# Attention and a mixture of experts on one core: the experts' weights spread by DMA from a scratch row

## The chip, the core and the metric

The kernel runs on one core of a Trainium2 chip. The core has TensorE (PE, matrix products and transposes into PSUM), VectorE (DVE), ScalarE (ACT), GpSimd (POOL) and SyncE (SP, which here only issues DMAs), each with its own queue of instructions that it works through in order. They meet at semaphores. Sixteen DMA engines move data between device memory and SBUF, for whichever engine issued the transfer. The metric is the device time in microseconds (us); smaller is better.

## The reference

The input is 128 sequences of 64 tokens with 128 features, in float32. First, cross attention with 16 heads of 8 features is added; then a mixture of 8 experts, of which each token uses 4:

```python
x = x + xattn(layernorm(x), ctx, ctx, Wq, Wk, Wv)      # relu on q, k, v; softmax; 16 heads
t = layernorm(x)
w = softmax(t @ router_w)                              # [tokens, 8]
w, idx = top_k(w, 4);  w = w / sum(w)
h = gelu(t @ up_w[e])                                  # 128 -> 512, for each expert e
x = x + sum over chosen e of  w[e] * (h @ down_w[e])   # 512 -> 128
```

## The kernel before

The 8192 tokens are cut into 16 groups of 512. All experts are computed for all tokens, and the result of each is multiplied by its weight, which is zero for the four that a token does not use. Features stand on the 128 partitions and tokens along them, so the weight of expert e is a row of 512 numbers that has to stand on all 128 partitions (`wb`) before it can be multiplied with the expert's output.

The order of work is written out by hand. `by_group` runs three stages beside each other: the experts of group g, the `back` of group g+1 (scores, softmax, attention, second layer norm, routing) and the `front` of group g+2 (loads, first layer norm, keys, queries, values). A group has 32 slots (`U`), one for each quarter (`CH` = 4) of each expert's hidden layer. In each slot every engine does its part of `experts`, then of `front` and `back`, as far as the slot has one. Steps 0 to 13 have all three stages, step 14 has no front, step 15 has the experts alone, and `drain` follows.

In slot s of `experts`:
- PE makes the up product of unit s (`p_u`, three passes of 512 columns, L841 to L843) and the down product of unit s - 3 (`LAG`), which adds four units in `p_y`.
- ACT makes GELU into `h_full` (L565) and, in even slots, `h_hi` (L570), the rounded part. DVE makes `h_hi` in the other slots (L815). `h_lo`, the rest, is made by DVE (L818) or, in the slots of `POOL_LOW` (0 to 7 and 9, 10, 11, then odd slots up to 23 but 19), by POOL (L487).
- Each fourth slot an expert is finished, weighed by DVE (`prod`, L793) and added by POOL (`acc`, L477).

How a weight comes onto all partitions, before: DVE splits the weights of routing into a rounded part and a rest (`w_round`, `w_split`, L778 to L781). PE turns them at slot 2 (L1023), ACT copies them to `wT`. At slots 1, 5, 9, ... PE multiplies `wT` by a mask `pick` (L992), which writes the weight row of one expert onto all 128 partitions, into the half of `p_y` that is not being filled. One slot later ACT copies it to `wb` (L549), and one slot after that, at slots 3, 7, 11, ..., DVE weighs. POOL adds at slots 0, 4, 12, 16, ....

Slots of the other stages that matter: first layer norm at slots 4 (`var_eps`; `rstd` on POOL, L443) and 5 (`xn`, L637), turned by PE at slot 7 (L847); the key pieces are moved by SP from slot 11, the query pieces and the next inputs from slot 13 (L325, L353, L357, L394); exponentials on ACT at slot 12 (L531), their turns at slots 13 to 16 (L931). The second layer norm has slots 18 and 19, its rows are turned at slot 22. The router's logits come at slot 25 (L744), their powers on POOL at slots 25, 26, 27 and 29 (L467), the choice of experts on DVE at slot 31 (`w_sel`, L767). Routing starts at slot 24.

Of the kernel before, what the change touches and what calls it, by code (L numbers as in the profile page):

```python
# [18 lines left out]
def build(nc, x, ctx_in, wq, wk, wv, router_w, up_w, down_w, out):  # L19
# [63 lines left out]
    with ExitStack() as stack:  # L83
# [21 lines left out]
        pick = sb("pick", [P, E, P], F32R)  # L105
# [34 lines left out]
        wT = sb("wT", [P, TOK], F32R)  # L140
# [13 lines left out]
        w_round = sb("w_round", [P, PAIRS, E], F32R)  # L154
        w_split = sb("w_split", [P, PAIRS, 2, E])
# [6 lines left out]
        wb = sb("wb", [P, TOK])  # L162
# [30 lines left out]
        pick_ready = sem("pick_ready")  # L193
# [59 lines left out]
        def f32(ap):  # L253
            return ap.bitcast(F32)
# [88 lines left out]
        def _(sp):  # L343
# [72 lines left out]
        def _(pool):  # L416
            sel = raw_pick().rearrange("p (e m) -> p e m", e=E)
            nc.gpsimd.memset(ident[:], 0.0).then_inc(pool_const, 1)
            nc.gpsimd.memset(earlier[:], 1.0).then_inc(pool_const, 1)
# [10 lines left out]

            nc.gpsimd.affine_select(out=sel, in_=sel, compare_op=ALU.not_equal, fill=1.0, base=0,
                                    pattern=[[-1, E], [0, P]], channel_multiplier=1).then_inc(pool_const, 1)
            pool.wait_ge(pool_const, 7)
            nc.gpsimd.affine_select(out=sel, in_=sel, compare_op=ALU.not_equal, fill=1.0, base=-E,
                                    pattern=[[-1, E], [0, P]], channel_multiplier=1).then_inc(pool_const, 1)

# [625 lines left out]
```

## Time and profile before

| | |
|---|---|
| three runs | 1221.6 us median (1216.95 to 1224.4) |
| profiled execution | 1222.19 us |
| its span, first to last instruction | 1220.4 us |
| mean granted clock of PE | 0.986 |
| moved by DMA | 55.95 MB, nearly all by SP's queue |
| chain of work that ended last | PE 47%, DVE 26%, POOL 9%, issue 8% |

The profile is of one execution. Its busy shares say which engine could be the bound; the waits of an engine say where it is not its own bound. A wait is put down to what released it. The slots of a group can be found in a timeline by the order of their tiles.

### The profile page before, as it was taken

To read this page: it belongs to the slowest core of one execution; us is meant where nothing else is said; L and a number is where in the kernel's file an instruction comes from. 1 tells how busy PE (TensorE), PEld (TensorE's weight loads), DVE (VectorE), ACT (ScalarE), POOL (GpSimd) and SP (SyncE) were. 2 spreads that over 40 slices of the span, in tenths; PEclk is the share of its full clock that TensorE was granted. 3 is DMA by queue.
4 is the path that set the end of the run, shared out by engine and by line. 5 is a ranking of instruction groups with operands and counts; after the bars stand their busy time and mean duration, and the time that the engine had idled before them with its cause. 6 is when DMAs were issued, how large, how long until landed. Compare 5 with 4: busy or idle time off the path is not lost.

```text
span 1220.4 us, 18709 instructions
## 1 busy us (share of the span) xinstructions
PE 1113.3 (91%) x5987; PEld 913.3 (75%) x5987; DVE 963.8 (79%) x1945; ACT 691.0 (57%) x1109; POOL 696.3 (57%) x550
## 2 busy tenths in 40 slices
PE   3366999999999999999999999999999999999997
PEld 2365877878787777878777787877778787877875
DVE  6546797887979788797978879797887979788776
ACT  3023666565566656556665655666565566656564
POOL 4005475664747566474756647475664747565684
PEclk9977999999999999999999999999999999999999
DMA  7454522607053360705336170523417052330000
GB/s 200 56 58 38 71 26 42 64 14 84 8 67 38 42 64 15 91 1 67 38 42 63 15 90 1 78 28 43 63 15 79 12 70 35 50 38 10 1 9 9
DMA packets 132911, 55.95 MB, mean 46 GB/s; under 512 B 86224, under 2 KB 131664, under 8 KB 132816
## 3 DMA queue, kind: packets, MB, share of 16 engines
q1 hardware_dynamic: 132432, 54.23, 34.4%
q0 software_dynamic: 384, 0.53, 0.4%
q8 instruction: 50, 0.82, 0.3%
q14 instruction: 45, 0.37, 0.1%
HBM read 12.78 MB, written 4.19 MB: 14 GB/s over the span
## 4 chain that ended last, share of the span: by engine, by line
PE 47%; DVE 26%; POOL 9%; issue 8%; SPq 5%; ACT 2%; DMA 1%; DVEq 0%; POOLq 0%; ACTq 0%
PE p_m L949 8%; POOL h_lo L487 6%; DVE h_lo L818 6%; PE p_u L841 5%; PE p_y L841 4%; PE p_s L931 4%; PE p_u L843 4%; PE p_u L842 4%; SPq L325 4%; PE p_y L843 4%; PE p_y L842 4%; DVE prod L793 3%; DVE row_max L712 3%; DVE h_hi L815 3%; DVE xn L637 2%
## 5 line engine op out<-in xcount | busy, mean ns | idle before, releaser
L487 POOL TENSOR_TENSOR h_lo<-h_full,h_hi 128x512 fp32r<-128x512 f32 x256 | 342.1, 1341 | 315.4 <-DVE h_hi L815 302.0
L565 ACT ACTIVATE h_full<-p_u 128x512 f32<-128x512 f32 x512 | 306.8, 599 | 326.8 <-PE p_u L843 314.2
L818 DVE TENSOR_TENSOR h_lo<-h_full,h_hi 128x512 fp32r<-128x512 f32 x256 | 240.7, 946 | 51.0 <-ACT h_hi L570 47.5
L841 PE MATMUL p_u<-x_hi,up_hi 128*128 128x512 f32 x512 | 217.1, 424 | 0.0
L841 PE MATMUL p_y<-h_hi,dn_hi 128*128 128x512 f32 x512 | 205.3, 401 | 11.4 <-DVE h_lo L818 10.0
L843 PE MATMUL p_u<-x_hi,up_lo 128*128 128x512 f32 x512 | 202.5, 396 | 0.0
L842 PE MATMUL p_u<-x_lo,up_hi 128*128 128x512 f32 x512 | 201.8, 394 | 0.0
L843 PE MATMUL p_y<-h_hi,dn_lo 128*128 128x512 f32 x512 | 201.8, 394 | 0.0
L842 PE MATMUL p_y<-h_lo,dn_hi 128*128 128x512 f32 x512 | 201.0, 392 | 0.0
L815 DVE CAST h_hi<-h_full 128x512 fp32r<-128x512 f32 x272 | 131.3, 487 | 25.9 <-ACT h_full L565 23.8
L570 ACT ACTIVATE h_hi<-p_u 128x512 fp32r<-128x512 f32 x240 | 142.6, 594 | 0.0
L477 POOL TENSOR_TENSOR acc<-acc,prod 128x512 f32<-128x512 f32 x96 | 136.3, 1420 | 9.3 <-DVE prod L793 9.3
L467 POOL TENSOR_TENSOR expert_p<-e_base,logits 128x8 f32<-128x8 f32 x64 | 117.6, 1855 | 35.3 <-DVE logits L744 35.3
L841 PEld LDWEIGHTS p_y<-h_hi,dn_hi 128*128 128x128 f32 x512 | 96.0, 188 | 45.7 <-issue 24.1
L949 PEld LDWEIGHTS p_m<-v_rows,probsT 128*128 128x128 f32 x1024 | 122.1, 194 | 4.0 <-issue 2.7
L949 PE MATMUL p_m<-v_rows,probsT 128*128 128x36 f32 x1024 | 122.5, 288 | 2.2 <-DVE att L702 2.2
L843 PEld LDWEIGHTS p_y<-h_hi,dn_lo 128*128 128x128 f32 x512 | 96.1, 188 | 23.5
L843 PEld LDWEIGHTS p_u<-x_hi,up_lo 128*128 128x128 f32 x512 | 96.4, 188 | 22.6
L842 PEld LDWEIGHTS p_y<-h_lo,dn_hi 128*128 128x128 f32 x512 | 96.2, 188 | 21.0
L841 PEld LDWEIGHTS p_u<-x_hi,up_hi 128*128 128x128 f32 x512 | 97.3, 190 | 13.9
L842 PEld LDWEIGHTS p_u<-x_lo,up_hi 128*128 128x128 f32 x512 | 97.4, 190 | 13.6
L915 PEld LDWEIGHTS p_s<-k_rows,q_rows 128*128 128x128 f32 x496 | 63.8, 198 | 53.2 <-issue 28.9
(131 smaller groups left out, 1616.9 us busy)
## 6 DMA issues: line engine op xcount, KB each, us to landing
k_rows<-k_hi SPq DMA_DIRECT2D x128, 64.0 KB
k_rows<-k_lo SPq DMA_DIRECT2D x128, 64.0 KB
q_rows<-q_hi SPq DMA_DIRECT2D x124, 64.0 KB
q_rows<-q_lo SPq DMA_DIRECT2D x124, 64.0 KB
c_in<-in_ctx_dram SPq DMA_DIRECT2D x16, 256.0 KB, 7.8
x_in<-in_x_dram SPq DMA_DIRECT2D x16, 256.0 KB, 8.1
v_rows<-v_sb SPq DMA_DIRECT2D x64, 64.0 KB, 5.0
out_dram<-c_in SPq DMA_DIRECT2D x16, 256.0 KB, 7.8
```

Source lines behind the costliest of these rows:

```text
L467: nc.gpsimd.tensor_tensor(expert_p[:, r, :], e_base[:], logits[:, r, :], ALU.pow).then_inc(powers, 1)
L477: nc.gpsimd.tensor_tensor(acc[:], acc[:] if e >= 2 else prod[:, 0, :], prod[:, e % 2, :], ALU.add).then_inc(acc_ready, 1)
L487: nc.gpsimd.tensor_tensor(h_lo[:, slot % NH, :], h_full[:, slot % NH, :], f32(h_hi[:, slot % NH, :]), ALU.subtract).then_inc(h_lo_pool, 1)
L565: nc.scalar.activation(h_full[:, slot % NH, :], p_u[:, slot % 2, :], ACT.Gelu_apprx_tanh).then_inc(h_full_ready, 1)
L570: nc.scalar.activation(h_hi[:, slot % NH, :], p_u[:, slot % 2, :], ACT.Gelu_apprx_tanh).then_inc(h_hi_act, 1)
L815: nc.vector.tensor_copy(h_hi[:, slot % NH, :], h_full[:, slot % NH, :]).then_inc(h_hi_dve, 1)
L818: nc.vector.tensor_tensor(h_lo[:, slot % NH, :], h_full[:, slot % NH, :], f32(h_hi[:, slot % NH, :]), ALU.subtract).then_inc(h_lo_dve, 1)
L841: nc.tensor.matmul(out, lhs_hi, rhs_hi, start=start, stop=False)
L842: nc.tensor.matmul(out, lhs_hi, rhs_lo, start=False, stop=False)
L843: return nc.tensor.matmul(out, lhs_lo, rhs_hi, start=False, stop=stop)
L915: mm = nc.tensor.matmul(pair_bank(g, r)[:, j // 4, j % 4 * S * SEQ:(j % 4 + 1) * S * SEQ], q_rows[:, j, r, :], k_rows[:, j, :, r, :], star ...
L949: mm = nc.tensor.matmul(p_m[:, t * w:(t + 1) * w], probsT[:, r % 2, t, :], vr[:, :, :, t], start=True, stop=True)
```

## The change

The weight row is no longer made by PE and ACT. DVE leaves the weights unsplit (`w_norm`); PE turns them as before, ACT copies 8 rows to `wT`. At slot 4, SP writes them to a scratch tensor in device memory (`w_dram`), waits for that, and loads the rows of experts 0 and 1, each onto 128 partitions. The rows of experts 2 to 7 are loaded by DMAs that ACT issues at slots 11, 15, ..., 31, each after a wait for the product that frees its half of `wb`, which now has two halves. The weighted products come two slots later (slots 9, 17, 21, 25, 29, and 1 and 5 of the next group), that of expert 1 at slot 12; POOL's additions come two slots later too. The down products wait for the product that frees their half of `p_y`. The masks and `pick` are gone.

```diff
-            def spread_weight(g, e):                      # PE
-                if e == 0:
-                    pe.wait_ge(wT_ready, g + 1)
-                if e or begun(g):
-                    pe.wait_ge(prod_ready, E * g + e)
-                nc.tensor.matmul(p_y[:, (e + 1) % 2, :], pick[:, e, :], wT[:], start=True, stop=True).then_inc(wb_made, 1)
...
-            def spread_weight(g, e):                      # ACT
-                act.wait_ge(wb_made, E * g + e + 1)
-                if e or begun(g):
-                    act.wait_ge(prod_ready, E * g + e)
-                nc.scalar.copy(wb[:], p_y[:, (e + 1) % 2, :]).then_inc(wb_ready, 1)
+            def spread_weight(g, odd, e):                 # ACT
+                act.wait_ge(prod_ready, E * g + e - 1)
+                act.dma_start(wb[:, e % 2, :], w_dram[odd, e:e + 1, :].broadcast_to([P, TOK])).then_inc(wb_loaded[e % 2], 16)
             def experts(g, odd, slot):
-                if slot % CH == 2:
-                    if slot > CH:
-                        spread_weight(g, slot // CH - 1)
-                    elif begun(g):
-                        spread_weight(g - 1, E - 1)
+                if slot % CH == 3 and slot // CH >= 2:
+                    spread_weight(g, odd, slot // CH)
...
+            def spread_weight(g, odd, e):                 # SP
+                if begun(g):
+                    sp.wait_ge(prod_ready, E * g + e - 1)
+                sp.dma_start(wb[:, e % 2, :], w_dram[odd, e:e + 1, :].broadcast_to([P, TOK])).then_inc(wb_loaded[e % 2], 16)
             def experts(g, odd, slot):
+                if slot == W_TURN + 2:
+                    sp.wait_ge(wT_ready, g + 1)
+                    sp.dma_start(w_dram[odd], wT[:]).then_inc(w_stored, 16)
+                    sp.wait_ge(w_stored, 16 * (g + 1))
+                    spread_weight(g, odd, 0)
+                    spread_weight(g, odd, 1)
...
             def experts(g, odd, slot):                    # POOL
-                if slot in (0, CH) and begun(g):
+                if slot in (2, CH + 2) and begun(g):
                     add(g - 1, E - 2 + slot // CH)
-                if slot % CH == 0 and slot // CH >= 3:
+                if slot % CH == 2 and slot // CH >= 3:
                     add(g, slot // CH - 2)
...
             def experts(g, odd, slot):                    # DVE
-                if slot % CH == 3:
-                    if slot > CH:
-                        weigh(g, slot // CH - 1)
+                if slot == EXP:
+                    weigh(g, 1)
+                elif slot % CH == 1 and slot != EXP + 1:
+                    if slot > 2 * CH:
+                        weigh(g, slot // CH - 2)
                     elif not first:
-                        weigh(g - 1, E - 1)
+                        weigh(g - 1, E - 2 + slot // CH)
...
-                    nc.vector.tensor_copy(w_round[:], w_norm[:]).then_inc(round_done, 1)
-                    nc.vector.tensor_copy(w_split[:, :, 0, :], f32(w_round[:]))
-                    nc.vector.tensor_tensor(w_split[:, :, 1, :], w_norm[:], f32(w_round[:]), ALU.subtract).then_inc(weights_ready, 1)
...
             def down(g, unit):                            # PE
-                if c == 0 and (e or begun(g)):
-                    pe.wait_ge(wb_ready, E * g + e)
+                if c == 0 and (e >= 2 or begun(g)):
+                    pe.wait_ge(prod_ready, E * g + e - 1)
```

The order on DVE around slot 19, before (from `h_lo` of slot 18; `stats` and `var_eps` belong to the second layer norm, `xn` is its result):

```order
L818 TENSOR_TENSOR h_lo<-h_full,h_hi 128x512
L624 BN_STATS stats<-x 128x6 x4
L627 MEMSET var_eps 128x4
L629 BN_AGGR mean_var<-stats 128x2 x4
L632 TENSOR_SCALAR var_eps<-mean_var 128x4
L793 TENSOR_TENSOR prod<-p_y,wb 128x512
L815 CAST h_hi<-h_full 128x512
L818 TENSOR_TENSOR h_lo<-h_full,h_hi 128x512
L637 TENSOR_SCALAR xn<-x,mean_var,rstd 128x128 x4
L818 TENSOR_TENSOR h_lo<-h_full,h_hi 128x512
```

and changed:

```order
L800 TENSOR_TENSOR h_lo<-h_full,h_hi 128x512
L609 BN_STATS stats<-x 128x6 x4
L612 MEMSET var_eps 128x4
L614 BN_AGGR mean_var<-stats 128x2 x4
L617 TENSOR_SCALAR var_eps<-mean_var 128x4
L797 CAST h_hi<-h_full 128x512
L800 TENSOR_TENSOR h_lo<-h_full,h_hi 128x512
L622 TENSOR_SCALAR xn<-x,mean_var,rstd 128x128 x4
L800 TENSOR_TENSOR h_lo<-h_full,h_hi 128x512
L773 TENSOR_TENSOR prod<-p_y,wb 128x512
```

The weighted product has moved from before slot 19 to behind `xn` and the `h_lo` of slot 20.

The order on POOL from slot 24 to slot 4 of the next group, before (`expert_p` are the powers of routing, `rstd` is of the first layer norm):

```order
L477 TENSOR_TENSOR acc<-acc,prod 128x512
L467 TENSOR_TENSOR expert_p<-e_base,logits 128x8 x3
L477 TENSOR_TENSOR acc<-acc,prod 128x512
L467 TENSOR_TENSOR expert_p<-e_base,logits 128x8
L477 TENSOR_TENSOR acc<-acc,prod 128x512
L487 TENSOR_TENSOR h_lo<-h_full,h_hi 128x512 x4
L477 TENSOR_TENSOR acc<-acc,prod 128x512
L487 TENSOR_TENSOR h_lo<-h_full,h_hi 128x512
L443 TENSOR_TENSOR rstd<-var_eps,minus_half 128x4
```

and changed, from slot 25:

```order
L463 TENSOR_TENSOR expert_p<-e_base,logits 128x8
L473 TENSOR_TENSOR acc<-acc,prod 128x512
L463 TENSOR_TENSOR expert_p<-e_base,logits 128x8 x3
L473 TENSOR_TENSOR acc<-acc,prod 128x512
L483 TENSOR_TENSOR h_lo<-h_full,h_hi 128x512 x2
L473 TENSOR_TENSOR acc<-acc,prod 128x512
L483 TENSOR_TENSOR h_lo<-h_full,h_hi 128x512 x3
L439 TENSOR_TENSOR rstd<-var_eps,minus_half 128x4
```

Between the first power and the last there is one addition as before; the addition that stood ahead of the powers now stands among them, and that of slot 4 has gone behind `rstd`.

## Rows read from the trace of the kernel before

**Rows 1.** The page's busy time: us, share of the span, instructions of each engine.

```profile
PE 1113.3 (91%) x5987; PEld 913.3 (75%) x5987; DVE 963.8 (79%) x1945; ACT 691.0 (57%) x1109; POOL 696.3 (57%) x550
```

**Rows 2.** Busy time by stretch (instructions), clock, DMA share, GB/s: one group; slots 29 to 7.

```profile
602.40:673.51 71.11, 68.40 (x376) 56.14 (x376) 58.55 (x121) 42.68 (x70) 42.73 (x33) 1.00 0.42 45
665.00:690.00 25.00, 22.93 (x115) 17.82 (x115) 23.66 (x46) 13.88 (x26) 19.12 (x14) 1.00 0.00 1
```

**Rows 3.** PE's waits, 300 to 1000 us (total, times, longest); PE's timeline, slot 7 of two groups.

```profile
PE p_t L847 <- DVE xn L637: 17.9, 10, 1.8
PE p_y L841 <- DVE h_lo L818: 5.4, 9, 0.6
...
614.84 0.65 PE L847 MATMUL p_t<-ident,xn 128*128 128x128 f32 x4 [1.79 <-DVE xn L637]
685.97 0.66 PE L847 MATMUL p_t<-ident,xn 128*128 128x128 f32 x4 [1.79 <-DVE xn L637]
```

**Rows 4.** PE's timeline, slots 21 and 22: start, us, line, operation, [idle before <- releaser].

```profile
650.83 0.39 PE L992 MATMUL p_y<-wT,pick 128*128 128x512 f32 x1
651.06 0.39 PE L841 MATMUL p_u<-x_hi,up_hi 128*128 128x512 f32 x1
...
651.51 0.39 PE L843 MATMUL p_u<-x_hi,up_lo 128*128 128x512 f32 x1
652.50 0.47 PE L841 MATMUL p_y<-h_hi,dn_hi 128*128 128x512 f32 x1 [0.60 <-DVE h_lo L818]
...
653.03 0.40 PE L843 MATMUL p_y<-h_hi,dn_lo 128*128 128x512 f32 x1
653.43 0.66 PE L847 MATMUL p_t<-ident,xn 128*128 128x128 f32 x4
```

**Rows 5.** DVE's timeline, slot 19.

```profile
649.47 0.69 DVE L793 TENSOR_TENSOR prod<-p_y,wb 128x512 f32<-128x512 f32 x1
...
650.52 1.82 DVE L818 TENSOR_TENSOR h_lo<-h_full,h_hi 128x512 fp32r<-128x512 f32 x1
652.27 1.10 DVE L637 TENSOR_SCALAR xn<-x,mean_var,rstd 128x128 f32<-128x128 f32 x4
```

**Rows 6.** Timelines of POOL and DVE: last power and choice, `rstd` of slot 4, addition at slot 20.

```profile
597.07 2.10 POOL L467 TENSOR_TENSOR expert_p<-e_base,logits 128x8 f32<-128x8 f32 x1
599.23 1.28 DVE L767 SCALAR_TENSOR_TENSOR w_sel<-rank,expert_p 128x32 f32<-128x32 f32 x1
610.50 1.20 POOL L443 TENSOR_TENSOR rstd<-var_eps,minus_half 128x4 f32<-128x4 f32 x1
...
650.51 1.29 POOL L477 TENSOR_TENSOR acc<-acc,prod 128x512 f32<-128x512 f32 x1
```

**Rows 7.** PE's timeline, slot 13 of step 14, which has no query product.

```profile
1120.34 0.40 PE L992 MATMUL p_y<-wT,pick 128*128 128x512 f32 x1
...
1121.13 1.06 PE L931 MATMUL p_s<-ident,probs 128*128 128x128 f32 x8 [0.39 <-ACT probs L531]
```

**Rows 8.** Timelines of ACT and PE: GELU of slot 19, up product of slot 21.

```profile
647.54 0.60 ACT L565 ACTIVATE h_full<-p_u 128x512 f32<-128x512 f32 x1 [0.31 <-PE p_u L843]
...
649.44 0.39 PE L841 MATMUL p_u<-x_hi,up_hi 128*128 128x512 f32 x1
```

**Rows 9.** SP's timeline of DMA issues (start, time of issue): the first, and one burst.

```profile
0.81 0.40 SPq L345 DMA_DIRECT2D h_full<-in_L_xattn_Wk_dram  x1
...
636.00 4.97 SPq L325 DMA_DIRECT2D q_rows<-q_lo  x2
...
647.38 2.27 SPq L325 DMA_DIRECT2D q_rows<-q_lo  x2
...
657.06 4.35 SPq L394 DMA_DIRECT2D v_rows<-v_sb  x4
```

**Rows 10.** The tile `c_in`, loaded by 256 KB transfers: from issue to landing.

```profile
DMA to landing us min/median/max: 2.3/7.8/10.3
```

**Rows 11.** DVE's timeline, the last slot of the last group.

```profile
1211.03 1.65 DVE L818 TENSOR_TENSOR h_lo<-h_full,h_hi 128x512 fp32r<-128x512 f32 x1
```

More of the change, by code:

```diff
@@ L139, in build @@
         x2_lo = sb("x2_lo", [P, 2, TOK], F32R)
-        wT = sb("wT", [P, TOK], F32R)
+        wT = sb("wT", [E, TOK])
+        w_dram = nc.dram_tensor("w_dram", [2, E, TOK], F32).ap()
         logit_max = sb("logit_max", [P, PAIRS])
@@ L161, in build @@
         h_lo = sb("h_lo", [P, NH, TOK], F32R)
-        wb = sb("wb", [P, TOK])
+        wb = sb("wb", [P, 2, TOK])
         prod = sb("prod", [P, 2, TOK])
@@ L233, in build @@
         wT_turned = sem("wT_turned")
-        round_done = sem("round_done")
         compared = sem("compared")
         wT_ready = sem("wT_ready")
-        wb_made = sem("wb_made")
-        wb_ready = sem("wb_ready")
+        w_stored = sem("w_stored")
+        wb_loaded = [sem(f"wb_loaded_{k}") for k in (0, 1)]
         up_done = sem("up_done")
@@ L258, in raw_weights @@
             return probs[:].rearrange("p r h k -> p (r h k)")
-        def raw_pick():
-            return h_full[:, 2:4, :].rearrange("p a m -> p (a m)")
         def raw_down():
@@ L429, in _ @@
                                     pattern=[[1, E], [-1, E]], channel_multiplier=0).then_inc(pool_const, 1)
[L431 to L435, printed above, removed]
             nc.gpsimd.memset(f32(k_rows[:]), 0.0).then_inc(k_zeroed, 1)
@@ L572, in drain @@
             def drain(g):
-                spread_weight(g - 1, E - 1)
+                pass
             by_group(act, front, back, experts, drain)
@@ L764, in back @@
                     dve.wait_ge(powers, PAIRS * (g + 1))
-                    dve.wait_ge(route_step, 6 * g + 2)
+                    dve.wait_ge(route_step, 5 * g + 2)
                     nc.vector.scalar_tensor_tensor(out=w_sel[:].rearrange("p r e -> p (r e)"), in0=rank[:].rearrange("p r e -> p (r e)"),
@@ L769, in back @@
                                                    op0=ALU.is_lt, op1=ALU.mult).then_inc(route_step, 1)
[L770 removed]
+                    dve.wait_ge(route_step, 5 * g + 3)
                     nc.vector.tensor_reduce(w_sum[:], w_sel[:], AX.X, ALU.add).then_inc(route_step, 1)
[L772 removed]
+                    dve.wait_ge(route_step, 5 * g + 4)
                     nc.vector.reciprocal(w_inv[:], w_sum[:]).then_inc(route_step, 1)
[L774 removed]
+                    dve.wait_ge(route_step, 5 * g + 5)
                     nc.vector.tensor_tensor(w_norm[:], w_sel[:], w_inv[:].unsqueeze(2).broadcast_to([P, PAIRS, E]),
[L776 to L781 removed]
+                                            ALU.mult).then_inc(weights_ready, 1)
             def weigh(g, e):
                 dve.wait_ge(down_done, U * g + CH * (e + 1))
[L786 removed]
+                dve.wait_ge(wb_loaded[e % 2], 16 * (E // 2 * g + e // 2 + 1))
                 if e >= 2:
@@ L792, in weigh @@
                     dve.wait_ge(acc_ready, (E - 1) * g)
-                nc.vector.tensor_tensor(prod[:, e % 2, :], p_y[:, e % 2, :], wb[:], ALU.mult).then_inc(prod_ready, 1)
+                nc.vector.tensor_tensor(prod[:, e % 2, :], p_y[:, e % 2, :], wb[:, e % 2, :], ALU.mult).then_inc(prod_ready, 1)
             def residual(g, odd):
@@ L823, in drain @@
             def drain(g):
+                weigh(g - 1, E - 2)
                 weigh(g - 1, E - 1)
@@ L832, in _ @@
             pe.wait_ge(w_loaded, 64)
-            pe.wait_ge(pool_const, 5)
+            pe.wait_ge(pool_const, 4)
             for i in range(3):
@@ L1013, in experts @@
                     down(g - 1, U + slot - LAG)
-                if c == 1:
-                    if e:
-                        spread_weight(g, e - 1)
-                    elif not first:
-                        spread_weight(g - 1, E - 1)
                 if slot == W_TURN:
@@ L1022, in experts @@
                     for r in range(PAIRS):
-                        mm = nc.tensor.transpose(p_m[0:2 * E, r * P:(r + 1) * P],
-                                                 w_split[:, r, :, :].rearrange("p a e -> p (a e)"), ident[:])
+                        mm = nc.tensor.transpose(p_m[0:E, r * P:(r + 1) * P], w_norm[:, r, :], ident[:])
                     mm.then_inc(wT_turned, 1)
@@ L1031, in drain @@
                     down(g - 1, unit)
-                    if unit == U - 2:
-                        spread_weight(g - 1, E - 1)
                 turn_out(g - 1)
```

27 lines of the change are left out of this document (6 added, 21 removed).

## The prediction

> **What bounds the kernel now.** I read first the busy shares: TensorE (PE) at 91%, VectorE (DVE) at 79%, the others at 57% [rows 1]. So the unit that is removed from PE may count, unless PE's idle time lies where DVE or GpSimd (POOL) decides. Then one group's period, 71.13 us, by the same transpose in two successive groups [rows 3]; of it PE is busy 68.40 us, with 2.2 us a slot on average [rows 2]. Then PE's waits: in the middle of the run it stops at three places of each group, of which two matter: 1.79 us before the turn of the first layer norm's rows (slot 7, it waits for DVE `xn`), and 0.60 us before the down product of slot 22 (it waits for DVE `h_lo`) [rows 3, 4]. Between slot 7 and slot 25 PE is otherwise the pace; from slot 26 to slot 7 of the next group DVE and POOL are. A gain on PE therefore counts in the first stretch only, and the stretch of slots 26 to 7 must be argued from DVE and POOL.
>
> **PE: the spreading matmul goes.** The next matmul starts 0.23 us after it (650.83 to 651.06) [rows 4]. There are eight in a group. Those at slots 29, 1 and 5 lie ahead of the wait at slot 7 and the one at slot 25 behind that slot's up product, so they give nothing. Slots 9, 17 and 21 give 0.23 each. At slot 13 the exponentials are nearly late: in the group without a query product PE lost 1121.13 - 1120.34 - 0.23 = 0.56 us there [rows 7]; in the full groups that product takes 3 x 0.23 = 0.69, so 0.13 is the room, and this spread gives 0.13. Sum 0.82 us a group.
>
> **DVE and POOL around slot 19.** Before the second layer norm's `xn`, DVE runs a weighted product (649.47, 0.69 us) and then the `h_lo` that took 1.82 us, in the company of POOL's addition at 650.51 [rows 5, 6]; the same shape takes 0.7 us elsewhere. The product now comes at slot 21, the addition at slot 22, so `h_lo` and `xn` come 0.6 + 1.1 us earlier. PE lost 652.50 - 651.51 - 0.23 = 0.76 us at the down product and 653.43 - 653.03 - 0.23 = 0.17 at the turn [rows 4]. Both fit in that 1.7: 0.93 us a group. What is late next is the product at slot 21 and the addition at slot 22; two slots follow before PE wants what lies behind them, so I cost them at nothing (if the addition slows a neighbouring `h_lo` as this one was, up to 1.1 us of cover is used up).
>
> **Slots 26 to 7.** POOL's fourth power ends at 597.07 + 2.10 = 599.17, and DVE's `w_sel` starts at 599.23 [rows 6]: both arrive together. The change takes one product (0.69) off DVE before it, but between the first power and the last POOL has one addition, now as before, so its powers end no sooner and `w_sel` stays where it is. Behind it DVE loses three small casts, some 0.4 us, and gains the product of expert 6 (0.6): `h_hi` of slot 1 comes 0.2 later. POOL then has, before `rstd` (610.50), the same five pieces in another order, one idle gap of 0.4 less. Net 0.1 us earlier. DVE's product of slot 5 lies in the wait for `rstd`. PE's down product of slot 3 now waits for the product that DVE makes at slot 1, behind `w_sel`, and may stand some 0.3 us; it is covered by the 1.79 us that PE waits at slot 7 anyway, and without that cover it would cost itself. The other new waits of PE, on a product two slots back, take the place of waits on ACT's copies and were met before.
>
> **ACT.** Eight copies of 0.6 us go, six DMA issues come, each behind a wait for a product made two slots before. Behind an issue that waits stand the GELUs of that slot and the next; PE's up product two slots later waits for them, and DVE's `h_hi`. The product that the issue waits for is made two slots earlier on DVE, and none stands at slots 3 and 7, where DVE is late (SP has those two, with nothing behind them until slot 11): no price. Where SP is idle an issue costs as SP's first, 0.40 us [rows 9]. The tight one is slot 19: ACT is free at 647.54 - 0.31 = 647.23; its GELU (0.60) must end by 649.44 [rows 8], so the issue may take 649.44 - 0.60 - 647.23 = 1.6 us. SP issues without a pause there, two in 2.27 us [rows 9]. The lower end is 0.40; the upper is one issue of SP (1.14) and one of its own at the slowest of the burst, 4.97 / 2 = 2.5, together 3.6. I take half an issue of SP and 0.40, 1.0 us, since the nearest row of the same place is the 2.27: that is inside 1.6. For spread I charge 0.15 us a group; the bounds are 0 and 3.6 - 1.6 = 2.0. By the Trainium skill (Perfetto Trace Analysis, DMA Instruction, HWDGE) an issuing engine locks the descriptor generator for itself and the wait for the lock is in its recorded time. By that rule ACT would wait for the one issue in hand, which is the sum above.
>
> **DMA.** The store and the loads of experts 0 and 1 run from slot 4 while the engines are idle, share 0.00 between 665 and 690 [rows 2]; expert 0 is wanted at slot 9, five slots of 2.2 = 11 us later, against two landings of 2.3 each, the shortest for 256 KB [rows 10]: hidden. Experts 4 and 5 are loaded in SP's burst, with six slots of at least 1.4 (six products of 0.23), some 8.5 to 9 us, to land. The same size landed in 2.3 to 10.3 us, median 7.8 [rows 10], mostly behind SP's own queue. I take 5, between the shortest and the median, as ACT's transfers have nothing of their own ahead: no wait. The Trainium skill (DMA: Bandwidth & Descriptors, Queues, rings and completion order) says that each DMA engine takes turns between SP's and ACT's rings. By it the loads would pass SP's backlog; no row here has both queues at work. What is added (eight loads of 256 KB a group) also delays the query pieces, whose last issue ends before 657.06 [rows 9], in slot 24; PE wants them eight slots of at least 1.4 later, 11 us, against a longest landing of 10.3: nothing.
>
> **Both ends.** At the start POOL's masks and DVE's cast hide under weights and pieces in flight. In the drain `h_lo` took 1.65 us beside an addition [rows 11]; that addition now comes later: about 0.8 us less.
>
> **The sum.** A full group: 0.82 + 0.93 + 0.10 = 1.85, less 0.15: 1.7; 14 of them 23.8. The group without a front: 0.93, and about four spreads, 0.9: 1.8. The last: eight spreads, 1.84, and the drain's 0.8: 2.6. Together 28.2. The profiled execution took 1222.19 us (0.6 above the median shown, which is less than a run differs from the next): 1194.0.
>
> **Rivals.**
> 1. *ACT pays for SP's burst.* For it: SP's issues there are slow and back to back. Against it: ACT's own row of transfers is empty. At the upper bound 2.0 us a group in 15 groups instead of 0.15: 28 us, 1222; half of that 1208.
> 2. *Weights late.* Expert 5 at the longest landing, 10.3, with 8.5 in hand, holds DVE 1.8 us at slot 29, of which about 0.6 is cover before `w_sel`: 1.2 x 14 = 17 us, 1211.
> 3. *ACT is shut out* (slower). SP's next issue follows within 0.04 us, and if ACT never gets in between, its issue at slot 19 waits until SP's last one ends, 657.06 + 4.35 = 661.41 [rows 9], 14.2 us, of which 1.6 is cover. With 12.6 us for 14 groups it ends at 1194 + 176 = 1370. It decides the sign from 1.6 + 1.85 = 3.5 us of blocking. Against it: a fair lock.
> 4. *The gain is swallowed* by POOL and DVE in slots 26 to 7, if an addition in the new place slows the chain to `xn` as much as the one at slot 19 did `h_lo` (1.1 us): 1209; with both, about no change.
>
> **Chances.** Forecast 0.60, between 1184 and 1204. Rival 1 0.14, half of it faster. Rival 2 0.06, evenly over the three. Rival 3 0.12. Rival 4 0.08, of which 0.03 faster and 0.04 the same. A difference of 1% (12 us) is what a measurement tells from none. Faster: 0.60 + 0.07 + 0.02 + 0.03 = 0.72. Same: 0.07 + 0.02 + 0.04 = 0.13. Slower: 0.12 + 0.02 + 0.01 = 0.15. The range runs from 1183, every spread of PE counted and nothing charged to ACT, to 1224, rival 1 in full; that leaves out rival 3 and the tails.
>
> **What would show it.** Right: the period at 69.3 to 69.6; no wait of PE for `h_lo` at slot 22; still about 1.7 us for `xn` at slot 7; `w_sel` waiting for POOL; ACT's issues below 1.6 us. Wrong: an ACT issue above that with PE waiting for `h_full` at slot 21, DVE products that wait for a DMA, or a longer gap before slot 7.

## The result, and the profile after

| | before | after |
|---|---|---|
| median of four runs, us | 1222.09 (1216.95 to 1224.4) | 1237.79 (1228.91 to 1239.47) |
| profiled execution, us | 1222.19 | 1237.41 |
| its span, us | 1220.4 | 1235.7 |

The changed kernel is 1.1% slower: the ratio of the times is 1.0109, with an interval of 1.0067 to 1.0151. That lies outside the range of 1183 to 1224, on the side to which 0.15 was given.

The page of the changed kernel: busy us, share of the span and instructions by engine; the chain that ended last; two queues of DMA issues (KB each, median us from issue to landing).

```profile
PE 1107.3 (90%) x5859; PEld 897.9 (73%) x5859; DVE 986.1 (80%) x1895; ACT 616.8 (50%) x981; POOL 696.6 (56%) x547
...
PE 43%; DVE 18%; POOL 18%; issue 14%; SPq 3%; ACT 2%; DMA 1%; DVEq 0%; POOLq 0%; ACTq 0%
...
wb<-w_dram ACTq DMA_DIRECT2D x96, 256.0 KB, 4.8
...
wb<-w_dram SPq DMA_DIRECT2D x32, 256.0 KB, 3.1
```

Against [rows 1], PE has 128 products less and ACT 128 instructions less, and both are busy for less time. DVE has 50 instructions less and is busy for 22 us more: its instructions have become longer. In the chain POOL stands at 18% where it stood at 9%. This is the first sign that the time went to DVE and POOL, not to ACT or the DMAs.

**Where PE stands still.** The waits of PE from 300 to 1000 us (total, times, longest), and its timeline at slots 3, 6, 7, 22 and 24 of one group:

```profile
PE p_t L830 <- DVE xn L622: 26.6, 19, 2.5
PE p_s L898 <- DVE probs L701: 15.3, 19, 1.2
PE p_y L824 <- POOL h_lo L483: 4.6, 10, 0.5
...
902.38 1.11 PE L898 MATMUL p_s<-k_rows,q_rows 128*128 128x128 f32 x8 [0.44 <-DVE probs L701]
908.94 1.11 PE L898 MATMUL p_s<-k_rows,q_rows 128*128 128x128 f32 x8 [1.21 <-DVE probs L701]
913.81 0.66 PE L830 MATMUL p_t<-ident,xn 128*128 128x128 f32 x4 [2.31 <-DVE xn L622]
950.76 0.66 PE L830 MATMUL p_t<-ident,xn 128*128 128x128 f32 x4 [0.34 <-DVE xn L622]
954.25 0.47 PE L824 MATMUL p_y<-h_hi,dn_hi 128*128 128x512 f32 x1 [0.46 <-POOL h_lo L483]
```

Before, PE lost 1.79 us at slot 7 [rows 3], 0.17 us at slot 3, nothing at slot 6 and 0.60 us at slot 22 [rows 4]. Now it loses 0.44, 1.21 and 2.31 us at slots 3, 6 and 7, 0.34 us at slot 22 (for `xn`) and 0.46 us at slot 24. The wait for `h_lo` at slot 22 has gone, as forecast. The waits at slots 3 and 6 are for `probs`, which DVE makes: DVE is late through the whole stretch, not at its end only.

**What makes DVE late.** DVE's timeline in slots 1 to 7 (start, us, line, operation), and POOL's beside it:

```profile
896.61 1.27 DVE L752 SCALAR_TENSOR_TENSOR w_sel<-rank,expert_p 128x32 f32<-128x32 f32 x1 [0.46 <-POOL expert_p L463]
...
900.18 0.67 DVE L773 TENSOR_TENSOR prod<-p_y,wb 128x512 f32<-128x512 f32 x1
...
902.85 1.23 DVE L797 CAST h_hi<-h_full 128x512 fp32r<-128x512 f32 x1
...
906.44 1.32 DVE L617 TENSOR_SCALAR var_eps<-mean_var 128x4 f32<-128x4 f32 x1
...
908.81 0.67 DVE L773 TENSOR_TENSOR prod<-p_y,wb 128x512 f32<-128x512 f32 x1
...
909.74 4.02 DVE L622 TENSOR_SCALAR xn<-x_in,mean_var,rstd 128x128 f32<-128x128 f32 x4
```

```profile
902.51 1.28 POOL L473 TENSOR_TENSOR acc<-acc,prod 128x512 f32<-128x512 f32 x1
903.75 3.98 POOL L483 TENSOR_TENSOR h_lo<-h_full,h_hi 128x512 fp32r<-128x512 f32 x3
907.84 1.02 POOL L439 TENSOR_TENSOR rstd<-var_eps,minus_half 128x4 f32<-128x4 f32 x1
909.90 1.33 POOL L483 TENSOR_TENSOR h_lo<-h_full,h_hi 128x512 fp32r<-128x512 f32 x1 [1.04 <-DVE h_hi L797]
911.20 1.25 POOL L473 TENSOR_TENSOR acc<-acc,prod 128x512 f32<-128x512 f32 x1
912.42 1.25 POOL L483 TENSOR_TENSOR h_lo<-h_full,h_hi 128x512 fp32r<-128x512 f32 x1
```

The same place in the kernel before, `xn` on DVE and POOL's pieces beside it:

```profile
825.18 2.97 DVE L637 TENSOR_SCALAR xn<-x_in,mean_var,rstd 128x128 f32<-128x128 f32 x4 [0.98 <-POOL rstd L443]
```

```profile
825.05 2.50 POOL L487 TENSOR_TENSOR h_lo<-h_full,h_hi 128x512 fp32r<-128x512 f32 x2
```

The four pieces of `xn` take 4.02 us. The same shape in the second layer norm takes 1.10 us with POOL idle [rows 5], and in the kernel before this `xn` took 2.97 us beside two pieces of POOL's. Now its neighbours on POOL are three pieces of 1.25 to 1.33 us, which have hardly grown. One of the three is the addition of expert 7, now at slot 6, which used to stand ahead of `rstd`. A similar length stands at `h_hi` of slot 3 (1.23; 0.66 before), which overlaps the addition of expert 6, and at `var_eps`, which takes 1.32 us for 128x4 elements (0.30 before) beside an `h_lo` of POOL's.

The Trainium skill (SBUF — State Buffer, Who interferes with whom) says that DVE and GpSimd share a pair of ports as an exclusive lock: a cast or `tensor_scalar` in a two-port mode and an operation of GpSimd's fully block each other, an operation of DVE with two SBUF inputs contends with one of GpSimd's that reads SBUF, and one with at most one SBUF input outside these modes does not. The trace agrees: the `xn` pieces are `tensor_scalar`, and with none, two and three neighbours on POOL they take 1.10, 2.97 and 4.02 us; `row_max`, a reduction of values in PSUM, takes 1.21 us beside POOL (at 904.00) as elsewhere.

**The period.** From `xn` to `xn`, groups at full clock take 71.83 us against 71.13, 0.70 more. By pieces of the group:

| stretch | before | after |
|---|---|---|
| second norm's logits to `w_sel` | 9.22 | 9.27 |
| `w_sel` to start of `xn` (slot 5) | 12.58 | 13.13 |
| `xn` | 2.97 | 4.02 |
| end of `xn` to logits | 46.36 | 45.42 |

Slots 26 to 7 lost 0.05 + 0.55 + 1.05 = 1.65 us where 0.10 was forecast as gained. The rest gained 0.94 where the forecast had 0.82 + 0.93 = 1.75. PE itself did gain most of that up to slot 22: from its turn at slot 7 to that at slot 22 it takes 950.76 - 913.81 = 36.95 us, against 653.43 - 614.84 = 38.59 before [rows 3, 4], 1.64 less. It gave 0.70 back between slot 22 and the logits, 0.46 of it in the wait at slot 24.

**The clock.** Some groups take 1.5 us more. The windows of the changed kernel (length, busy time of PE, PEld, DVE, ACT and POOL, granted clock, DMA share, GB/s): a group that starts at full clock, the 8 us behind its second `xn`, and a whole group that begins at a lower clock.

```profile
262.00:333.90 71.90, 66.94 (x366) 54.26 (x366) 60.70 (x119) 38.06 (x61) 42.83 (x33) 1.00 0.47 74
333.87:341.87 8.00, 7.95 (x34) 6.59 (x35) 6.04 (x8) 3.36 (x6) 2.72 (x3) 0.79 0.00 0
...
407.30:480.60 73.30, 68.40 (x366) 55.42 (x366) 61.04 (x118) 38.06 (x61) 42.81 (x33) 0.98 0.44 73
```

In six of the fourteen groups of this execution the granted clock of the 8 us behind slot 7 is 0.79 to 0.81, that is, part of them ran at 1.2 GHz instead of 2.4. PE had just stood still for 0.44, 1.21 and 2.31 us within 12 us. In the kernel before, where it stood for 0.17 and 1.79, no group shows it. The sum over the profiled execution, from the first `xn` to the last: 13 x 0.70 = 9.1, and 6.5 for the five falls that lie between (four of 1.5 and one of 0.5), together 15.6; measured are (1053.42 - 113.86) - (1038.51 - 114.28) = 15.3, the whole difference of the spans.

### The profile page after: what moved, and what is told of

The parts are those of the page before. It is cut to its first block, busy times and chain, and to the rows that moved or that the text cites. A ratio compares the mean times of both kernels' runs of the same rounds, so it can differ in the third digit from the quotient of the medians.

```text
span 1235.7 us, 18300 instructions
## 1 busy us (share of the span) xinstructions
PE 1107.3 (90%) x5859; PEld 897.9 (73%) x5859; DVE 986.1 (80%) x1895; ACT 616.8 (50%) x981; POOL 696.6 (56%) x547
## 4 chain that ended last, share of the span: by engine, by line
PE 43%; DVE 18%; POOL 18%; issue 14%; SPq 3%; ACT 2%; DMA 1%; DVEq 0%; POOLq 0%; ACTq 0%
PE p_m L932 10%; POOL expert_p L463 7%; POOL h_lo L483 6%; PE p_s L914 5%; POOL acc L473 4%; PE p_u L824 4%; PE p_u L825 4%; PE p_u L826 4%; PE p_y L824 3%; DVE xn L622 3%; PE p_y L825 3%; PE p_y L826 3%; DVE row_max L697 3%; DVE probs L701 3%; DVE stats L609 2%
## 5 line engine op out<-in xcount | busy, mean ns | idle before, releaser
L483 POOL TENSOR_TENSOR h_lo<-h_full,h_hi 128x512 fp32r<-128x512 f32 x256 | 350.5, 1374 | 335.9 <-DVE h_hi L797 325.8
L800 DVE TENSOR_TENSOR h_lo<-h_full,h_hi 128x512 fp32r<-128x512 f32 x256 | 212.8, 832 | 46.4 <-ACT h_hi L562 42.7
L824 PE MATMUL p_y<-h_hi,dn_hi 128*128 128x512 f32 x512 | 208.3, 407 | 11.7 <-POOL h_lo L483 9.0
L825 PE MATMUL p_y<-h_lo,dn_hi 128*128 128x512 f32 x512 | 204.4, 399 | 0.0
L825 PE MATMUL p_u<-x_lo,up_hi 128*128 128x512 f32 x512 | 204.3, 399 | 0.0
L797 DVE CAST h_hi<-h_full 128x512 fp32r<-128x512 f32 x272 | 167.6, 616 | 20.6 <-ACT h_full L557 13.7
L463 POOL TENSOR_TENSOR expert_p<-e_base,logits 128x8 f32<-128x8 f32 x64 | 120.9, 1968 | 39.9 <-DVE logits L729 39.9
L473 POOL TENSOR_TENSOR acc<-acc,prod 128x512 f32<-128x512 f32 x96 | 129.2, 1346 | 7.4 <-DVE prod L773 7.2
L932 PEld LDWEIGHTS p_m<-v_rows,probsT 128*128 128x128 f32 x1024 | 126.0, 201 | 5.6 <-issue 5.6
L932 PE MATMUL p_m<-v_rows,probsT 128*128 128x36 f32 x1024 | 128.2, 294 | 1.3 <-DVE att L687 1.3
```

The lines of the kernel that those rows point to most:

```text
L463: nc.gpsimd.tensor_tensor(expert_p[:, r, :], e_base[:], logits[:, r, :], ALU.pow).then_inc(powers, 1)
L473: nc.gpsimd.tensor_tensor(acc[:], acc[:] if e >= 2 else prod[:, 0, :], prod[:, e % 2, :], ALU.add).then_inc(acc_ready, 1)
L483: nc.gpsimd.tensor_tensor(h_lo[:, slot % NH, :], h_full[:, slot % NH, :], f32(h_hi[:, slot % NH, :]), ALU.subtract).then_inc(h_lo_pool, 1)
L797: nc.vector.tensor_copy(h_hi[:, slot % NH, :], h_full[:, slot % NH, :]).then_inc(h_hi_dve, 1)
L800: nc.vector.tensor_tensor(h_lo[:, slot % NH, :], h_full[:, slot % NH, :], f32(h_hi[:, slot % NH, :]), ALU.subtract).then_inc(h_lo_dve, 1)
L824: nc.tensor.matmul(out, lhs_hi, rhs_hi, start=start, stop=False)
```

## Experiments

Two theories. **A**: operations of DVE and POOL hold each other up, and what counts is where the product and the addition of experts 6 and 7 stand against the first layer norm. **B**: the new DMA traffic, 256 KB for each weight row, slows the engines' work on SBUF or keeps data away. The fall of the clock is taken as a consequence of PE's waits and has its own run. Each ratio is to the kernel before, timed beside the run; it took 1225.8 us beside e1 to e4, 1224.4 beside e5 to e8 and 1224.8 beside e9 to e11. Periods are from one profiled execution each.

**e1_add_at_8.** The changed kernel, with the addition of expert 7 at slot 8 instead of slot 6.

```diff
-                if slot in (2, CH + 2) and begun(g):
-                    add(g - 1, E - 2 + slot // CH)
+                if slot == 2 and begun(g):
+                    add(g - 1, E - 2)
+                if slot == 8 and begun(g):
+                    add(g - 1, E - 1)
```

> The changed kernel with one addition of POOL moved: that of expert 7 from slot 6 to slot 8 of the next group. Theory A (DVE and POOL hold each other up): in the changed kernel this addition runs beside the four pieces of xn at slot 5, which take 4.0 us instead of 2.97; moved away, xn takes about 3.0, PE waits some 1.3 us instead of 2.3 at slot 7, the period falls from 71.84 by up to 1.0 (less some 0.4 if the product at slot 9 now waits for the addition), and the low clock after slot 7 is gone: 1237 - 14 x 0.6 to 1.0 - 9, about 1214 to 1220. Theory B (the added DMA traffic slows the engines' access to SBUF): nothing changes, 1237, xn stays at 4.0.

Measured: 1218.49 us, ratio to before 0.9945 (0.9933 to 0.9958). DVE's `xn` in the middle of the run, and PE's turn of it:

```profile
895.25 3.05 DVE L624 TENSOR_SCALAR xn<-x_in,mean_var,rstd 128x128 f32<-128x128 f32 x4
...
898.35 0.66 PE L832 MATMUL p_t<-ident,xn 128*128 128x128 f32 x4 [1.34 <-DVE xn L624]
```

With two neighbours on POOL instead of three, `xn` takes 3.05 us again, PE waits 1.34 instead of 2.31, the period is 70.88 (0.95 less) and no group has a lower clock. One line turns a kernel that is 1.1% slower than before into one that is 0.55% faster.

**e2_old_slots.** The weights still come by DMA and the traffic is the same, but products stand at slots 3, 7, 11, ..., additions at 0, 4, 12, ..., as before, and ACT's issues at slots 9, 13, ....

```diff
-                if slot in (2, CH + 2) and begun(g):
+                if slot in (0, CH) and begun(g):
                     add(g - 1, E - 2 + slot // CH)
-                if slot % CH == 2 and slot // CH >= 3:
+                if slot % CH == 0 and slot // CH >= 3:
                     add(g, slot // CH - 2)
...
-                if slot % CH == 3 and slot // CH >= 2:
+                if slot % CH == 1 and slot // CH >= 2:
                     spread_weight(g, odd, slot // CH)
...
-                if slot == EXP:
-                    weigh(g, 1)
-                elif slot % CH == 1 and slot != EXP + 1:
-                    if slot > 2 * CH:
-                        weigh(g, slot // CH - 2)
+                if slot % CH == 3:
+                    if slot > CH:
+                        weigh(g, slot // CH - 1)
...
```

> One part alone: the weights are spread by DMA as in the changed kernel, but products and additions stay at the slots of the kernel before (3, 7, 11 and 0, 4, 12), and ACT issues its loads two slots earlier. Theory A: xn takes 2.97 as before, the chain to slot 7 is as before or some 0.4 shorter (three small operations less), PE saves the spreads in slots 9 to 21: the period is 70.0 to 70.6, the time 1207 to 1215. Theory B: the traffic is the same as in the changed kernel, so h_hi, var_eps and xn are as long as there and the time stays near 1237.

Measured: 1206.22 us, ratio 0.985 (0.9809 to 0.9891), period 70.33. DVE's `xn`:

```profile
606.47 2.97 DVE L622 TENSOR_SCALAR xn<-x_in,mean_var,rstd 128x128 f32<-128x128 f32 x4 [0.98 <-POOL rstd L439]
```

With all the DMAs and the old places the period is 0.80 below the kernel before, and the wait of 0.98 for `rstd` ahead of `xn` is back. Theory B falls.

The 0.80 looks like the 0.82 that was forecast for the spreads, but it stands elsewhere. By the pieces of the group, the stretch from `xn` to the logits, which holds the spreads that were counted, is only 0.11 shorter (46.25). The rest is 0.16 from the logits to `w_sel` (9.06) and 0.53 from `w_sel` to `xn` (12.05), where DVE has lost its three small casts. PE's waits (300 to 1000 us) show why:

```profile
PE p_y L821 <- DVE h_lo L798: 8.1, 10, 0.8
PE p_s L895 <- DVE probs L701: 7.2, 30, 0.4
```

PE now stands 0.81 us for `h_lo` at slot 22 instead of 0.60, and 0.36 us for `probs` at slot 9, where it had no wait before: 0.57 of the 0.69 us that the spreads at slots 9, 17 and 21 took.

**e3_adds_67_late.** The kernel before, no DMA of weights, with the additions of experts 6 and 7 at slots 2 and 6.

```diff
-                if slot in (0, CH) and begun(g):
+                if slot in (2, CH + 2) and begun(g):
                     add(g - 1, E - 2 + slot // CH)
```

> The kernel before, with nothing changed but the place of two additions on POOL: those of experts 6 and 7 at slots 2 and 6 instead of 0 and 4. No DMA is added. Theory A: xn at slot 5 takes 4.0 us instead of 2.97 and starts at the same time or up to 0.4 earlier; the period is 71.7 to 72.1 and the time 1229 to 1245, the upper half if the clock falls after slot 7. Theory B: 1222, xn at 2.97.

Measured: 1230.27 us, ratio 1.0035 (1.0014 to 1.0056), period 71.51. DVE's `xn`, then POOL's pieces beside it:

```profile
901.77 4.02 DVE L637 TENSOR_SCALAR xn<-x_in,mean_var,rstd 128x128 f32<-128x128 f32 x4
```

```profile
901.93 1.31 POOL L487 TENSOR_TENSOR h_lo<-h_full,h_hi 128x512 fp32r<-128x512 f32 x1 [0.44 <-DVE h_hi L815]
903.20 1.28 POOL L477 TENSOR_TENSOR acc<-acc,prod 128x512 f32<-128x512 f32 x1
904.44 1.26 POOL L487 TENSOR_TENSOR h_lo<-h_full,h_hi 128x512 fp32r<-128x512 f32 x1
```

The stretched `xn` appears to the hundredth in a kernel that has nothing of the change but the place of two additions. That is A from the other side. The period grows by 0.38, not by the 1.05 of `xn`: the addition that is gone from ahead of `rstd` gives some of it back.

**e4_pe_kept_busy.** The changed kernel, with seven products of 512 columns, which nothing reads, on PE ahead of its wait for `xn` at slot 7.

```diff
                 if slot == TURN_X:
-                    pe.wait_ge(xn_ready[0], g + 1)
...
                         pe.wait_ge(cT_lo_ready, g + 1)
+                        for _ in range(7):
+                            nc.tensor.matmul(p_t[:], w_hi[:, 0, :], cT_hi[:], start=True, stop=True)
...
+                    pe.wait_ge(xn_ready[0], g + 1)
```

> The changed kernel, in which PE makes seven products of 512 columns that nobody reads (1.6 us) ahead of its wait for xn at slot 7. If the fall of the clock after that wait is what makes six of the fourteen groups 1.5 us longer, all periods are 71.84 and the time is 9 us shorter, 1228. If those groups are longer for another reason, it stays at 1237.

Measured: 1232.76 us, ratio 1.0063 (1.004 to 1.0085). A window of two groups and the 8 us that follow the end of its first `xn`:

```profile
836.45:980.27 143.82, 137.16 (x748) 111.03 (x748) 121.50 (x235) 76.17 (x122) 85.87 (x66) 1.00 0.48 74
840.51:848.51 8.00, 7.95 (x41) 6.62 (x42) 6.57 (x11) 4.56 (x8) 3.89 (x3) 1.00 0.04 6
```

From the second of these groups on all periods are 71.9, PE waits 0.71 instead of 2.31 us at slot 7, and no group falls to the lower clock. So the falls follow from PE's standing still ahead of slot 7. They cost 6.5 us in the trace of the changed kernel. The medians differ by 5.0 us, but the intervals of the two ratios (1.0067 to 1.0151 and 1.004 to 1.0085) overlap, so the gain in time is not shown beyond the noise; the trace shows the clock. The rest of the slowdown remains.

**e5_third_late.** e2 with the product of expert 3 at slot 21 and its addition at slot 22, so that the slot 22 term stands alone.

```diff
-                if slot % CH == 0 and slot // CH >= 3:
+                if slot % CH == 0 and slot // CH >= 3 and slot != 20 or slot == 22:
...
-                if slot % CH == 3:
+                if slot % CH == 3 and slot != 19:
...
+                if slot == 21:
+                    weigh(g, 3)
```

> The kernel with the weights by DMA and the old slots (period 70.33), with only the product of expert 3 moved from slot 19 to 21 and its addition from slot 20 to 22. This is the prediction's second term alone: h_lo of slot 19 falls from 1.81 to 0.7, the wait of PE at slot 22 goes, the period falls by up to 0.93, to 69.4, and the time by 13 us, to 1193. If the addition at slot 22 holds up a neighbour instead, as the changed kernel's trace hints (PE waits 0.46 for POOL's h_lo at slot 24), it falls by 0.3 to 0.6, to 1198 to 1202.

Measured: 1229.58 us, ratio 1.0035 (1.0011 to 1.0058), period 71.59: 1.26 us a group worse than e2 instead of better. ACT's timeline, then PE's:

```profile
512.63 0.33 ACTq L542 DMA_DIRECT2D wb<-w_dram  x1
513.06 1.09 ACT L557 ACTIVATE h_full<-p_u 128x512 f32<-128x512 f32 x2 [3.62 <-DVE prod L773]
```

```profile
513.71 0.50 PE L823 MATMUL p_u<-x_hi,up_hi 128*128 128x512 f32 x1 [1.45 <-ACT h_full L557]
```

The expectation missed what this edit itself adds: ACT's issue at slot 21 waits for the product that DVE makes in the same slot, two GELUs stand behind it, and PE loses 1.45 us. The issue itself takes 0.33 us. This run says nothing on the term, but shows why the issues must stay two slots behind the product.

**e6_both.** e5 with the addition of expert 7 at slot 8, and the wait ahead of the next group's first product relaxed by that one addition.

```diff
-                if slot in (0, CH) and begun(g):
-                    add(g - 1, E - 2 + slot // CH)
+                if slot in (0, 2 * CH) and begun(g):
+                    add(g - 1, E - 2 + slot // (2 * CH))
...
-                    dve.wait_ge(acc_ready, (E - 1) * g)
+                    dve.wait_ge(acc_ready, (E - 1) * g - 1 + e)
```

> As the one before, and the addition of expert 7 moved from slot 4 to slot 8, behind the layer norm's xn. POOL's chain to rstd at slot 4 gets 1.25 us shorter, DVE no longer waits 0.98 for it, xn stays at 2.97: PE's wait at slot 7 falls by up to 0.98, the period to 68.4 to 69.5, the time to 1180 to 1195.

Measured: 1217.19 us, ratio 0.9937 (0.9917 to 0.9958), period 70.58. It has the same flaw as e5 and is 1.01 us a group better.

**e7_seventh_late.** e2 with the edit of e6.

> The kernel with the weights by DMA and the old slots (period 70.33), with only the addition of expert 7 moved from slot 4 to slot 8, out of the way of both rstd and xn. If the place of an addition beside the first layer norm is worth what the theory says (its own time ahead of rstd, 0.98 of which DVE waits), the period falls by 0.7 to 1.0 and the time to 1193 to 1197; if PE's wait there has another cause, it stays at 1206.

Measured: 1193.79 us, ratio 0.974 (0.9715 to 0.9764), period 69.30, again 1.03 below its parent. PE's waits (300 to 1000 us):

```profile
PE p_y L821 <- DVE h_lo L798: 8.0, 10, 0.8
PE p_t L827 <- DVE xn L622: 7.5, 10, 0.8
PE p_s L895 <- DVE probs L701: 7.2, 30, 0.4
```

The addition of expert 7 hurts wherever it stands between slots 4 and 6: ahead of `rstd` it delays `xn`, behind it it stretches `xn`. Behind `xn` it does neither, and PE's wait at slot 7 falls from 1.8 to 0.75 us.

**e8_6_7_old.** The changed kernel with the products and additions of experts 6 and 7 alone back in their old slots.

```diff
-                if slot in (2, CH + 2) and begun(g):
+                if slot in (0, CH) and begun(g):
...
-                elif slot % CH == 1 and slot != EXP + 1:
-                    if slot > 2 * CH:
-                        weigh(g, slot // CH - 2)
-                    elif not first:
-                        weigh(g - 1, E - 2 + slot // CH)
+                elif slot % CH == 1 and slot != EXP + 1 and slot > 2 * CH:
+                    weigh(g, slot // CH - 2)
+                elif slot == U - 1:
+                    weigh(g, E - 2)
+                elif slot == 3 and not first:
+                    weigh(g - 1, E - 1)
```

> The changed kernel with the products and additions of experts 6 and 7 alone back in their old slots (31 and 3, 0 and 4), all others two slots later. If the loss of the changed kernel lies wholly in these two, xn takes 2.97, h_hi of slot 3 0.66, var_eps 0.3, and the period is 70.33 or, with a part of the gain at slot 22, down to 69.9: 1199 to 1206. If the other moved additions cost something in their new places too, it is above 70.5, over 1209.

Measured: 1207.46 us, ratio 0.9857 (0.9838 to 0.9876), period 69.93, full clock everywhere. PE's waits (300 to 1000 us):

```profile
PE p_t L830 <- DVE xn L622: 21.4, 20, 1.8
PE p_y L824 <- POOL h_lo L483: 4.9, 11, 0.5
```

The whole loss lies in experts 6 and 7: without their move the period falls by 1.91 us. This run moves product and addition of both experts together, so it does not say which of them costs how much. Against e2, in which experts 0 to 5 stand in their old slots too, the period is only 0.40 lower: 0.82 is gained from `xn` to the logits (45.43 against 46.25), and 0.42 is lost from there to the next `xn`. Of the 20 waits for `xn`, half are those of slot 22, at 0.35 us, and the 0.5 for POOL's `h_lo` at slot 24 is new.

**e9_third_clean.** e6 with the issue of slot 21 moved to slot 23, two behind its product.

```diff
-                if slot % CH == 1 and slot // CH >= 2:
+                if slot % CH == 1 and slot // CH >= 2 and slot != 21 or slot == 23:
```

> The kernel with the weights by DMA, the old slots and the addition of expert 7 at slot 8 (period 69.30, 1194), with product and addition of expert 3 two slots later (21 and 22) and, other than in the first try, ACT's load of expert 5 at slot 23 instead of 21. In that try ACT stood at slot 21 until DVE had made the product of the same slot (its GELU waited 3.6 us for it), and the period was 71.6. If that wait was the loss, the period is now 68.4 to 68.9 (the wait at slot 22, 0.93, gone, up to half of it given back at slot 24): 1182 to 1189. If the moved product is itself the loss, it stays above 70.5: over 1210.

Measured: 1198.32 us, ratio 0.9797 (0.9749 to 0.9845), period 69.37: 1.21 below e6, which is the price of the flaw, but no better than e7's 69.30, where 68.4 to 68.9 was expected. PE's waits (300 to 1000 us):

```profile
PE p_m L991 <- DVE w_norm L760: 8.1, 10, 0.8
PE p_t L829 <- DVE xn L622: 7.5, 10, 0.8
...
PE p_y L823 <- POOL h_lo L483: 4.6, 10, 0.5
```

PE's wait of 0.8 us for `h_lo` at slot 22 is gone, one of 0.46 at slot 24 is new, and still PE begins the router's products 0.79 us earlier, counted from its turn at slot 7 (41.22 us behind it, 42.01 in e7). The logits nevertheless come 0.21 us later than in e7 (46.44 against 46.23 from the end of `xn`). DVE's timeline shows why, with POOL's beside it:

```profile
647.20 1.43 DVE L797 CAST h_hi<-h_full 128x512 fp32r<-128x512 f32 x1 [1.26 <-ACT h_full L557]
```

```profile
647.05 1.29 POOL L473 TENSOR_TENSOR acc<-acc,prod 128x512 f32<-128x512 f32 x1
```

The `h_hi` of slot 25, just ahead of the logits, takes 1.43 us in every group instead of 0.43: the addition of expert 4, held up behind that of expert 3, now runs beside it. This is theory A once more, at another place. The logits being no earlier, routing is not either, and PE, which is, waits 0.81 us for `w_norm` at slot 2.

**e10_after_mended.** e8 with the edit of e6: addition of expert 7 at slot 8.

> The changed kernel with the products of experts 6 and 7 and the addition of 6 in their old slots (period 69.93) and, in addition, the addition of expert 7 at slot 8. The move from 4 to 8 was worth 1.03 a group in the other kernel; here the same: the period is 68.8 to 69.1 and the time 1190 to 1194.

Measured: 1193.56 us, ratio 0.9759 (0.9698 to 0.982), period 68.93, 1.00 below e8. So the changed kernel, with experts 6 and 7 taken out of its move, ends below the 69.3 to 69.6 that the sum had forecast, because the addition of expert 7 behind `xn` gives a microsecond that the sum did not have.

**e11_third_behind.** e9 with the product of expert 3 behind `h_hi` of slot 21 instead of ahead of it.

```diff
-                if slot == 21:
-                    weigh(g, 3)
                 dve.wait_ge(h_full_ready, U * g + slot + 1)
...
+                if slot == 21:
+                    weigh(g, 3)
                 if slot in DVE_LOW:
```

> As the first of these three, with the product of expert 3 behind h_hi of slot 21 instead of ahead of it. In the changed kernel PE waited 0.46 at slot 24 for POOL's h_lo of slot 21, whose input h_hi DVE made only after the product. If that is where half of the gain at slot 22 went, the wait is gone here and the period 0.3 to 0.5 shorter than in the first of these three; if the wait comes from POOL itself, the two are alike within 0.1.

Measured: 1188.24 us, ratio 0.9716 (0.9657 to 0.9775), period 68.94. PE's waits (300 to 1000 us):

```profile
PE p_m L991 <- DVE w_norm L760: 6.9, 10, 0.7
PE p_y L823 <- DVE prod L773: 1.4, 8, 0.3
```

The wait for POOL's `h_lo` at slot 24 has gone and 0.43 us with it. So that wait came from the product that stood ahead of the `h_hi` POOL needs. The long `h_hi` of slot 25 is still there (1.33 us at 644.21). Against e7, from which this kernel differs in expert 3's product and addition and one issue alone, the period is 0.36 lower. This is the fastest kernel of the study, 2.8% below the kernel before; its interval overlaps those of e7 and e10.

## Why the prediction was wrong

- **Slots 26 to 7, 0.10 earlier: this is the step that failed and decided the result.** It cost 1.65. I counted instructions and took POOL's as "the same five pieces in another order", and did not ask what DVE runs while POOL runs the one that moved. The addition of expert 7 went from ahead of `rstd` to beside `xn` and took 1.05 there (e1: 0.95 back; e3: the same 4.02 us without the rest of the change). That of expert 6 went beside `h_hi` of slot 3: 0.57. `var_eps` got a neighbour too: 1.0. Ahead of `xn` these two, with the 0.6 of the product that came in and less the 0.5 of the three casts and the 0.98 of the wait for `rstd`, come to 0.7 against the 0.55 of the table. What was forecast of the casts did happen (0.4 forecast, 0.5 in e2).
- **"DVE's product of slot 5 lies in the wait for `rstd`": wrong.** As `var_eps` and `probs` end later, that wait is gone: `rstd` ends at 908.86 and `xn` begins at 909.74, straight behind the product and an `h_hi`. The cover had been read from the kernel before and was used up by what came ahead of it.
- **Spreads of PE, 0.82, and slot 22, 0.93: most of it came on PE, half of it arrived.** In the changed kernel PE is 1.64 of the 1.75 us faster up to slot 22, and 0.94 is left at the logits. Here "what is late next ... I cost them at nothing" failed: DVE's product at slot 21 delays POOL's `h_lo`, for which PE waits 0.46 at slot 24 (e11: 0.43 back when the product stands behind `h_hi`). At slot 22 itself `xn` now waits 0.26 us for `rstd` and PE 0.34 for `xn`. The move of expert 3 alone is worth 0.36 (e11 against e7) or nothing (e9, -0.07), depending on which DVE operations it puts beside POOL's. The spreads alone give 0.11 in the stretch where they were counted (e2), since DVE is close behind PE there: "Between slot 7 and slot 25 PE is otherwise the pace" holds only while the spreads are in it. That the whole period of e2 falls by 0.80 is luck.
- **The clock had no term.** PE's added waits brought six falls to 1.2 GHz, 6.5 us of the 15.3 in the profiled execution. e1, e4 and e8 show none, so this is a consequence of the step above and not a cause beside it.
- **ACT, 0.15 a group: nothing to be seen.** Its issues take 0.33 us, also in the middle of SP's burst, against 1.0 assumed and 1.6 allowed. ACT's timeline at slot 19, then SP's beside it:

```profile
944.15 0.60 ACT L557 ACTIVATE h_full<-p_u 128x512 f32<-128x512 f32 x1 [2.69 <-PE p_u L826]
944.16 0.33 ACTq L542 DMA_DIRECT2D wb<-w_dram  x1
```

```profile
944.03 1.45 SPq L317 DMA_DIRECT2D q_rows<-q_lo  x2
```

- **Weights by DMA: right.** Their median landing is 4.8 us (ACT) and 3.1 us (SP) against 5 assumed, the longest 8.2, and no product waits for one.
- **`w_sel` bound by POOL: right**, 0.46 us of wait in each group from 300 to 1000 us (10 times, 4.6 us in all).
- **The rivals.** 1, 2 and 3, which had ACT or the DMAs as the culprit and held 0.32 of the chance, did not show. Rival 4 named the mechanism, an addition that slows the chain to `xn` by some 1.1 us, and the 1.05 fits; it was priced as a loss of one such piece, 1209, or of two, about no change, and had no term for `h_hi`, `var_eps` and the clock, so it did not end above the kernel before. It got 0.08, since the order of POOL's and DVE's work was compared for each engine by itself.

Of the signs named for a wrong forecast, "a longer gap before slot 7" is the one that came: 2.31 us instead of some 1.7.

**Open.** Which of the groups fall to the lower clock is not explained: with waits alike, six of fourteen do. No run separates the products of experts 6 and 7 from their additions in the changed kernel; only the addition of expert 7 stands alone (e1). Of the 0.70 us that PE gives back between slot 22 and the logits, 0.46 is explained. Theory A is read from operations that grow whenever one of POOL's runs beside them; what happens inside the engines no run shows.

## What to carry to other kernels

When a change moves an operation of POOL, write down what DVE runs beside it before and after, and charge each cast, `tensor_scalar` or operation with two inputs in SBUF that gets a new neighbour with up to one length of POOL's (here 0.6 to 1.05 us for neighbours of 1.25 to 1.33 us), wherever DVE is on the path. Cover that was read from the kernel before (a wait for `rstd`) holds only as long as what stands ahead of it is not lengthened. Where the engine that sets the pace comes to stand still for longer at several places in a row, look at its granted clock as well.

## What the runs showed of the hardware

- A `tensor_scalar` of 128x4 elements took 1.32 us beside an operation of POOL's, 0.17 us (948.10, second layer norm) without: the price is near the neighbour's length (1.25 to 1.33 us) and has little to do with the operation's size.
- Seven products that nothing reads kept PE's granted clock at 1.00 behind slot 7 in all groups (e4), where it was 0.79 to 0.81 in six of fourteen without them.
- A DMA issue of 256 KB on ACT's queue took 0.33 us beside SP's burst, in which two issues of SP's own took 1.45 us; all 96 issues on ACT's queue took 0.33 to 0.35 us.
- A weight row of 2 KB in device memory came onto 128 partitions in a median of 3.1 us (SP) and 4.8 us (ACT), 128 times in a run, at the longest 8.2 us, and e2, with all these transfers, has `xn` at the same 2.97 us as the kernel before.
